# Counting a graph's edges into its adjacency matrix with steps instead of one-hot targets

### What is the reference?

```python
# x: (625, 512), 20000 edges src -> dst, sorted by dst
loops = jnp.arange(n); src, dst = concat(src, loops), concat(dst, loops)
deg = segment_sum(ones, dst)                  # at least 1, by the loops
norm = rsqrt(deg)[src] * rsqrt(deg)[dst]
h = x @ W
x = segment_sum(h[src] * norm[:, None], dst) + b
```

### What does the change do?

A target tile D is no longer one-hot but a step over 126 places: ScalarE's Sign gives -1 or +1 in one pass, VectorE's compare gives 0 or 2. Neighbouring places of the counts then differ by twice the one-hot count, and the turning product takes the differences with a matrix `unstep` that has 0.5 and -0.5 on two diagonals (a constant added to all places drops out). ScalarE now makes three of the four D, VectorE one. Counts are copied out of PSUM unscaled; two more small products give the degree as a row and as a column, ScalarE takes the root of both, and VectorE takes the reciprocal and multiplies while it copies into C. The turning of a block moves ahead of the projection work between blocks.

```diff
--- before.py
+++ after.py
@@ -45,7 +45,7 @@
 LAST = NC + 2
 SW = NPAD + 2
 DW = NC + 1
-ACT_D = 2
+ACT_D = 3
 
 GE = 160
 GM, GT = 128, GE - 128
@@ -123,8 +123,13 @@
 
 
 
-        sqd = H[:, 1512:1512 + ACT_D * DW // 2].bitcast(BF16).rearrange("p (r n) -> p r n", r=ACT_D)
+        step_i = XT[:, 0:NCH * DW].bitcast(I32)
+        step_at = G[:, 640:640 + NCH * DW // 2].bitcast(F16).rearrange("p (t n) -> p t n", t=NCH)
+        step16 = G[:, 960:960 + DW // 2].bitcast(BF16)
+        unstep = H[:, 2392:2392 + NC]
+        disr = [H[0:NC, 1512 + b * DW:1512 + (b + 1) * DW] for b in range(2)]
         S = H[:, 0:RING * SW // 2].bitcast(BF16).rearrange("p (r n) -> p r n", r=RING)
         D = H[:, RING * SW // 2:RING * (SW + DW) // 2].bitcast(BF16).rearrange("p (r n) -> p r n", r=RING)
         assert RING * (SW + DW) // 2 <= 1512
@@ -138,7 +143,7 @@
         ew = 2 * EG - 1
         ef = small[:, 0:2 * RING * ew].rearrange("p (s j g) -> p s j g", s=2, j=RING)
         blin_b = H[:, 640:640 + DIM]
-        ct = [FB[0:NC, b * NPAD:b * NPAD + N_NODES] for b in range(2)]
+        ct = [FB[0:DW, b * 628:b * 628 + GROUP + LAST] for b in range(2)]
         XTn = XT[:, :].rearrange("p (k n) -> p k n", k=KD)
         Hn = H[:, :].rearrange("p (c n) -> p c n", c=NCH)
         Gw = G[:, :].rearrange("p (k n) -> p k n", k=KD)
...
@@ -419,6 +424,7 @@
             link(nc.gpsimd.memset(ident[:, :], 0.0))
             nc.gpsimd.affine_select(out=ident[:, :], in_=ident[:, :], compare_op=ALU.not_equal, fill=1.0, base=0,
                                     pattern=[[-1, 128]], channel_multiplier=1).then_inc(s_ident, 1)
+            nc.gpsimd.iota(step_i, pattern=[[NC, NCH], [1, DW]], base=-1, channel_multiplier=0).then_inc(s_stepi, 1)
             nc.gpsimd.memset(ones[:, :], 1.0).then_inc(s_ones, 1)
             link(nc.gpsimd.memset(ones16[:, :], 1.0))
 
@@ -428,7 +434,15 @@
 
             link(nc.gpsimd.memset(loops[:, :], 0.0))
             nc.gpsimd.affine_select(out=ident16, in_=ident16, compare_op=ALU.not_equal, fill=1.0, base=0,
-                                    pattern=[[-1, NC]], channel_multiplier=1).then_inc(s_loops, 1)
+                                    pattern=[[-1, NC]], channel_multiplier=1)
+            link(nc.gpsimd.memset(step16, 2.0))
+            nc.gpsimd.affine_select(out=step16, in_=step16, compare_op=ALU.is_ge, fill=0.0, base=0,
+                                    pattern=[[-1, DW]], channel_multiplier=1).then_inc(s_loops, 1)
+            link(nc.gpsimd.memset(unstep, 0.0))
+            link(nc.gpsimd.affine_select(out=unstep, in_=unstep, compare_op=ALU.not_equal, fill=0.5, base=0,
+                                         pattern=[[-1, NC]], channel_multiplier=1))
+            nc.gpsimd.affine_select(out=unstep, in_=unstep, compare_op=ALU.not_equal, fill=-0.5, base=-1,
+                                    pattern=[[-1, NC]], channel_multiplier=1).then_inc(s_unstep, 1)
             nc.gpsimd.memset(G[:, 1024:1024 + 4 * GE], 0.0).then_inc(s_winz, 1)
 
             pool.wait_ge(s_blk, NCH)
@@ -544,37 +558,33 @@
                 lo_g = act.value_load(ranges[0:1, 0, t:t + 1], min_val=0, max_val=EG - 1)
                 length = act.value_load(ranges[0:1, 1, t:t + 1], min_val=1, max_val=EG)
                 base = act.value_load(ranges[0:1, 2, t:t + 1], min_val=0, max_val=NCH * EG)
-                even = t * NC - t % 2
                 with act.Fori(0, length) as u:
-                    act.wait_ge(s_dhot, (base + u) * ACT_D + ACT_D)
-                    act.sem_inc(s_go, 1)
-                    for j in range(ACT_D):
-                        near = nc.scalar.activation(sqd[0:NC, j, :], iota[0:NC, even:even + DW], ACT.Square,
-                                                    bias=ef[0:NC, 1, j, bass.ds(lo_g + u, 1)], scale=-1.0)
-                    near.then_inc(s_near, 1)
-                    act.wait_ge(s_near, base + u + 1)
                     for j in range(ACT_D):
                         act.wait_ge(s_used, (base + u) * RING + j + 1)
-                        nc.scalar.activation(D[0:NC, j, :], sqd[0:NC, j, :], ACT.Relu, bias=ones[0:NC, 0:1], scale=-1.0).then_inc(s_dhot, 1)
+                        nc.scalar.activation(D[0:NC, j, :], step_at[0:NC, t, :], ACT.Sign, bias=ef[0:NC, 1, j, bass.ds(lo_g + u, 1)],
+                                             scale=-1.0).then_inc(s_dhot, 1)
+            def root_degree(t):
+                act.wait_ge(s_deg, t + 1)
+                if t >= 2:
+                    act.wait_ge(s_A, t - 1)
+                nc.scalar.activation(disr[t % 2], P[0:NC, 2 * (t % 3) + 1, 128:128 + DW], ACT.Sqrt, bias=ones[0:NC, 0:1]).then_inc(s_sq, 1)
 
             target_onehots(0)
             sqrt_var()
-            def into_c(t):
-                b0, cols = 2 * (t % 3), slice(t * NC, (t + 1) * NC)
-                act.wait_ge(s_turned, t + 1)
-                nc.scalar.activation(C[0:NC, 0:4, cols], P[0:NC, b0, 0:4 * NC].rearrange("p (m n) -> p m n", m=4), ACT.Copy)
-                nc.scalar.activation(C[0:NC, 4, cols], P[0:NC, b0 + 1, 0:NC], ACT.Copy).then_inc(s_A, 1)
 
             for t in range(NCH):
                 if t < NCH - 1:
                     target_onehots(t + 1)
-                    if t > 0:
-                        into_c(t - 1)
+                if t > 0:
+                    root_degree(t - 1)
                 b0 = 2 * (t % 3)
                 act.wait_ge(s_blk, t + 1)
-                nc.scalar.activation(dis_c[0:NC, t:t + 1], P[0:NC, b0 + 1, LAST - 1:LAST], ACT.Sqrt, bias=ones[0:NC, 0:1]).then_inc(s_sq, 1)
+                if t >= 2:
+                    act.wait_ge(s_turned, t - 1)
+                nc.scalar.activation(ct[t % 2][:, 0:GROUP], P[0:DW, b0, 0:GROUP], ACT.Copy)
+                nc.scalar.activation(ct[t % 2][:, GROUP:GROUP + LAST], P[0:DW, b0 + 1, 0:LAST], ACT.Copy).then_inc(s_ct, 1)
                 if t == 0:
 
                     act.wait_ge(s_wmid, 1)
@@ -584,12 +594,7 @@
                     nc.scalar.activation(wr_T[:, :, 0:15], P[:, 7, 0:KD * 15].rearrange("p (k o) -> p k o", k=KD), ACT.Copy).then_inc(s_wmidc, 1)
                 else:
                     copy_chunk(t - 1, 6)
-                act.wait_ge(s_disc, t + 1)
-                if t >= 2:
-                    act.wait_ge(s_turned, t - 1)
-                nc.scalar.activation(ct[t % 2][:, 0:GROUP], P[0:NC, b0, 0:GROUP], ACT.Copy, scale=dis_c[0:NC, t:t + 1])
-                nc.scalar.activation(ct[t % 2][:, GROUP:N_NODES], P[0:NC, b0 + 1, 0:NC], ACT.Copy, scale=dis_c[0:NC, t:t + 1]).then_inc(s_ct, 1)
-            into_c(3)
+            root_degree(NCH - 1)
             copy_chunk(4, 6)
             act.wait_ge(s_h0, 1)
             nc.scalar.activation(h0[0:NC, 0:4, :], P[0:NC, 7, :].rearrange("p (c n) -> p c n", c=4), ACT.Copy).then_inc(s_h0c, 1)
@@ -695,35 +700,40 @@
             def count_block(t):
 
                 b0 = 2 * (t % 3)
-                odd = t % 2
                 if t >= 3:
                     pe.wait_ge(s_A, t - 2)
                 length = pe.value_load(ranges[0:1, 1, t:t + 1], min_val=1, max_val=EG)
                 base = pe.value_load(ranges[0:1, 2, t:t + 1], min_val=0, max_val=NCH * EG)
 
-                nc.tensor.matmul(P[0:NC, b0, 0:4 * NC], ident16, loops[0:NC, 0:4 * NC], start=True, stop=False, skip_group_check=True)
-                nc.tensor.matmul(P[0:NC, b0 + 1, 0:LAST], ident16, loops[0:NC, 0:LAST], start=True, stop=False, skip_group_check=True)
+                w = GROUP - t * NC
+                nc.tensor.matmul(P[0:DW, b0, 0:4 * NC], step16[0:NC, :], loops[0:NC, w:w + 4 * NC], start=True, stop=False, skip_group_check=True)
+                nc.tensor.matmul(P[0:DW, b0 + 1, 0:LAST], step16[0:NC, :], loops[0:NC, w + 4 * NC:w + 4 * NC + LAST],
+                                 start=True, stop=False, skip_group_check=True)
                 with pe.Fori(0, length) as u:
                     for j in range(RING):
                         pe.wait_ge(s_onehot, (base + u) * RING + j + 1)
                         if j < ACT_D:
-                            pe.wait_ge(s_dhot, (base + u) * ACT_D + ACT_D + j + 1)
-                        hot = D[0:NC, j, odd:odd + NC]
-                        nc.tensor.matmul(P[0:NC, b0, 0:GROUP], hot, S[0:NC, j, 0:GROUP], start=False, stop=False, skip_group_check=True)
-                        nc.tensor.matmul(P[0:NC, b0 + 1, 0:LAST], hot, S[0:NC, j, GROUP:GROUP + LAST],
+                            pe.wait_ge(s_dhot, (base + u) * ACT_D + j + 1)
+                        nc.tensor.matmul(P[0:DW, b0, 0:GROUP], D[0:NC, j, :], S[0:NC, j, 0:GROUP], start=False, stop=False, skip_group_check=True)
+                        nc.tensor.matmul(P[0:DW, b0 + 1, 0:LAST], D[0:NC, j, :], S[0:NC, j, GROUP:GROUP + LAST],
                                          start=False, stop=False, skip_group_check=True).then_inc(s_used, 1)
 
-                w = GROUP - t * NC
```

(59 more changed lines are left out.)

### What does the profiler show before the change?

One profiled execution on the slowest core, in us unless ns is written; L12 is line 12 of the kernel. 1 busy time (PEld: TensorE's weight loads), 2 busy tenths in 40 slices (PEclk: granted clock), 3 DMA queues, 4 the chain that ended last, 5 costly groups with the idle time before them and its releaser, 6 DMA issues.

```text
span 602.5 us, 9948 instructions
## 1 busy us (share of the span) xinstructions
PE 533.4 (89%) x3110; PEld 284.4 (47%) x3110; DVE 191.6 (32%) x600; ACT 160.6 (27%) x548; POOL 62.2 (10%) x87
## 2 busy tenths in 40 slices
PE   1867887889999999999799999999998999878883
PEld 1534554634345647544454555555553364334432
DVE  5997778382431020036752010111111011101100
ACT  1667778302111101100221122222222042202210
POOL 3000000012000000000002222221112102112011
PEclk9979999999999999999889999999999999999999
DMA  6159910100201001022679989999999999999990
GB/s 122 14 204 430 427 54 1 35 0 0 79 10 71 0 0 70 0 89 92 220 278 383 424 348 422 419 424 423 425 426 419 418 427 415 419 423 429 418 399 23
DMA packets 25214, 145.79 MB, mean 242 GB/s; under 512 B 10335, under 2 KB 12585, under 8 KB 16738
## 3 DMA queue, kind: packets, MB, share of 16 engines
q1 hardware_dynamic: 21986, 142.91, 58.6%
q0 software_dynamic: 3200, 2.50, 2.0%
HBM read 142.38 MB, written 4.72 MB: 244 GB/s over the span
## 4 chain that ended last, share of the span: by engine, by line
PE 58%; DMA 19%; DVE 8%; ACT 6%; issue 5%; ACTq 2%; POOL 1%; SPq 0%; DVEq 0%; POOLq 0%
DMA w<-in_L_ffn_W 18%; PE P L1033 12%; PE P L977 11%; PE P L858 9%; PE P L868 7%; PE P L877 4%; ACT H L558 3%; ACT H L552 3%; PE P L712 2%; PE P L996 2%; DVE stats L1175 2%; DMA XT<-normed_rows,C 1%; PE P L821 1%; PE P L820 1%; PE P L817 1%
## 5 line engine op out<-in xcount | busy, mean ns | idle before, releaser
L977 PE MATMUL P<-w,H 128*64 128x512 f32 x480 | 109.2, 603 | 13.4 <-DMA w<-in_L_ffn_W 13.4
L1033 PE MATMUL P<-w,FB 128*64 128x256 f32 x1024 | 116.0, 382 | 5.4 <-DMA w<-in_L_ffn_W 5.4
L644 ACT ACTIVATE FB<-P,FB 128x64 f32<-128x64 f32 x256 | 54.2, 360 | 147.2 <-PE P L996 147.2
L1033 PEld LDWEIGHTS P<-w,FB 128*64 128x64 f32 x1024 | 72.0, 137 | 43.7 <-issue 10.6
L1435 DVE COPY H<-P 128x512 f32<-128x512 f32 x32 | 22.1, 692 | 217.0 <-PE P L977 217.0
L712 PE MATMUL P<-H 125*125 125x500 bf16 x176 | 59.6, 416 | 18.5 <-ACT H L558 18.0
L977 PEld LDWEIGHTS P<-w,H 128*64 128x64 f32 x480 | 35.0, 139 | 79.0 <-issue 62.7
L1157 DVE TENSOR_SCALAR H<-iota,small 125x626 bf16<-125x626 f16 x176 | 60.0, 380 | 14.1 <-issue 8.9
L858 PE MATMUL P<-G,XT 128*125 128x512 f32 x120 | 52.0, 593 | 0.0
L712 PEld LDWEIGHTS P<-H 125*125 125x125 bf16 x176 | 25.2, 143 | 44.4 <-ACT H L558 30.9
L868 PE MATMUL P<-C,H 125*128 125x313 f32 (+1 forms) x160 | 42.4, 426 | 0.0
(11 more groups left out here) (297 smaller groups left out, 443.3 us busy)
## 6 DMA issues: line engine op xcount, KB each, us to landing
w<-in_L_ffn_W SPq DMA_DIRECT2D x62, 2048.0 KB, 28.0
G<-in_L_gnn_W SPq DMA_DIRECT2D x3, 1024.0 KB, 5.3
xs<-in_x SPq DMA_DIRECT2D x1, 1120.0 KB
out<-xs SPq DMA_DIRECT2D x5, 224.0 KB
normed_rows<-xn SPq DMA_DIRECT2D x5, 224.0 KB
G<-in_L_ffn_W SPq DMA_DIRECT2D x1, 1024.0 KB, 5.0
C<-in_L_ffn_W SPq DMA_DIRECT2D x1, 1024.0 KB, 5.0
xs<-in_L_ffn_W SPq DMA_DIRECT2D x1, 1024.0 KB, 7.0
```

The costliest lines, as they stand in the source:

```text
L644: g = nc.scalar.activation(hT[:, m, :], P[:, 3 + rd, c * SA:(c + 1) * SA], ACT.Gelu, bias=bT[b][:, m:m + 1])
L977: mm = nc.tensor.matmul(P[g * SA:(g + 1) * SA, h, :], xT[b][:, k, :], w1a[k][:, h, g], start=(k == 0), stop=(k == KD - 1))
L1033: mm = nc.tensor.matmul(P[g * SA:(g + 1) * SA, 7, 0:256], hT[:, m, :], w2_sb[b][:, m, g * 256:(g + 1) * 256], start=False, stop=(m == MH - 1))
```

### How fast was the old version?

| what | value |
| --- | --- |
| median of 3 runs | 604.44 us (603.6 to 606.24) |
| the profiled execution's time | 604.25 us |
| its span | 602.5 us |
| TensorE matmul busy | 533.4 us, 89% of the span |
| VectorE busy | 191.6 us, 32% |
| ScalarE busy | 160.6 us, 27% |
| DMA moved | 145.79 MB, mean 242 GB/s |

### What happened to the run time?

Run time went down by 1.6%.

The changed kernel took 595.40 us (median of 4 runs, 594.13 to 596.69) against 604.53 us before; the ratio is 0.9838, with a 95% interval of 0.9801 to 0.9875. It is faster by 1.6%. The profiled execution has a span of 593.2 us against 602.5 us.

The account below looks back on a forecast made before the run. ScalarE's two-pass target tiles were taken to bound the counting step, then VectorE; 604.4 - 11.8 (loop) + 1.4 (start about 0.9, end about 0.5) = 594.0 us, range 588.5 to 600.5.

Parts of the forecast that it names:

- the end of the counting: Behind the last block's counting: the forecast put down a cost of about 0.5 us.
- What bounds the step: Counting loop: ScalarE's two-pass target tiles and wait for its own work set the 1.71 us step, VectorE close behind.
- The new step: Counting loop after the change: VectorE becomes the bound, 1.46 less 0.16 is 1.30, taken as 1.40 us with loop and semaphore costs.
- How many steps gain: Counting loop: about 38 of 44 steps save 0.31 us, 11.8 us; the rest are blocks' first steps or paced by TensorE.
- The start: Ahead of the counting: one more conversion and a split edge copy cost about 0.9 us.
- Block ends: Between blocks: VectorE's multiplying copies should lie under TensorE's work, seven turning matmuls instead of five; nothing counted.
- The strongest way to be wrong: Block ends: table reloads, VectorE's copies and longer turning delay five blocks by 4 us each, 612 us; chance of slower 0.06.

### Why was the prediction right, and where its terms were off?

The prediction was a gain of 10.4 us, to 594.0 us; the kernel went from 604.5 to 595.4 us. The direction, the range and the mechanism held. In the trace the matrix is ready 9.44 us earlier. The terms of the sum were off in size: the loop gained 2.4 us less than forecast, while the start, the ends of blocks and the end of the counting cost 1.45 us less. That the total came within 1.0 us of the trace is partly luck.

**What bounds the step: right, and shown.** The prediction took the step of 1.71 us for ScalarE's series of two passes for each of two target tiles, with a wait for itself between. With the series of two passes put back into the changed kernel (two target tiles on ScalarE, and a bias column on the second pass as before), the step was 1.72 us again in the third block and most of the fourth, and the product that needs the matrix started at 112.67 us, as before; the time was 0.9995 of before (0.9963 to 1.0026). So the main cause of the measured gain is the shorter counting loop, in which ScalarE's target tiles no longer take two passes in series: the counting of the five blocks fell from 71.78 to 62.39 us, 9.39 us of the 9.44 us by which the matrix is ready earlier. Part of that needs the second edit of the loop, the target tile moved from VectorE to ScalarE: with single passes but two target tiles on each engine the counting took 67.77 us, and VectorE, with six compares a step and no gaps, held the step at 1.50 us. So the single pass gave 4.0 us, and the moved tile 5.4 us more.

**The new step: right in size, from a base that was read too low.** It was put at 1.40 us: 1.46 us for a step that VectorE paced, less 0.16 us for the compare taken off it, and 0.10 us for loop costs. In blocks 3 to 5 most steps take 1.33 to 1.47 us, and VectorE's instructions follow one another almost without a wait. But the 1.46 us were not VectorE's alone. In the chain before, three matmuls of TensorE stand between the two starts on VectorE, at 42.37 and 43.83 us:

```profile
42.78 0.42 PE P L712
43.26 0.21 PE P L712
43.52 0.21 PE P L712
```

VectorE's own six compares take 1.50 us, and its five take 1.34 us (four starts of 0.29 to 0.30 us and one of 0.16 us); the other 0.04 us of the 1.38 us are waits at the loop's end. The chain of the changed kernel runs over VectorE's and ScalarE's tiles by turns. When the last target compare was moved from VectorE to ScalarE as well, the step fell to about 1.33 us, which shows that VectorE was the bound and not ScalarE, but by only some 0.06 us over the ring's waits between the engines.

**How many steps gain: mis-sized.** The prediction let 38 of 44 steps gain 0.31 us, 11.8 us in all; it was 9.39 us. The 26 steps of the last three blocks gained 7.61 us, 0.29 each, close to the forecast. The 18 steps of the first two blocks gained 1.78 us, 0.10 each. The prediction named steps that TensorE paces, but held them for few. In the second block TensorE takes its tiles 0.52 us apart, not 0.27, until the twelfth tile after the change and the ninth before it. The chain of the changed kernel shows it as one matmul behind the other:

```profile
39.72 0.42 PE P L718
40.25 0.41 PE P L718
40.77 0.26 PE P L718
```

The granted clock in this stretch, from 34.76 to 41.3 us, reads 0.54 (the lower level, 1.2 GHz, for most of it), after a stretch from 28 to 34 us in which TensorE had been busy 1.86 of 6 us. The lower clock lasts until 5.9 us behind the block's first tile here (34.76 to 40.7 us) and 4.6 us before the change (35.28 to 39.9 us), so that more tiles are slow after it. A step of four such tiles takes 2.1 us, in the kernels before and after and in all four variants with another loop. The first block starts in the same way, with eight slow tiles before the change and nine after; the trace's record of the clock begins only at 19.5 us before and 20.3 us after, where these tiles end, so the cause of that start is not shown. The rest is that TensorE's slow tiles cost the kernel before little: ScalarE kept its pace of 1.72 us through them, but for one step of 1.87 us in the first block and of 1.93 and 1.78 us in the second, and TensorE then caught up with it in steps of 1.45 to 1.73 us. So most of these steps had less than 0.31 us to gain.

**The start: mis-sized.** A cost of 0.9 us was put down for one more conversion and a split copy of the edges. ScalarE's register loads that need the block ranges did come 0.40 us later in the chain (12.54 against 12.14 us), but the first counting matmul came only 0.04 us later (15.66 against 15.62 us), since the first target tile now needs one pass and not two. With the two passes put back it came at 16.00 us. The forecast left out that the change shortens the same path it lengthens.

**Block ends: right, with a small gain that was not forecast.** The prediction counted nothing here, as VectorE's new copies into the matrix should lie under TensorE's work. The four gaps between blocks shrank from 17.11 to 16.59 us, mostly the second (3.31 to 2.69 us). At the end of the second, third and fourth block, TensorE's matmuls now follow each other up to the next block's first tile with no wait over 0.1 us; before, TensorE waited there for 0.9, 0.3 and 0.3 us. So VectorE's work does lie under TensorE's, as in the chain at the third block's end:

```profile
66.06 0.98 PE P L736 x8
67.04 0.88 PE P L749 x8
67.91 0.43 PE P L742 x4
```

At the end of the fourth block it does so only just. There the chain runs over VectorE, through a reciprocal over 126 columns, then copies, then register loads, to the next block's source tiles, and is back on TensorE in the fifth block's second step.

```profile
80.15 0.24 DVE H L1171
80.39 0.86 DVE H L1178
81.27 0.15 DVE dis_c L1179
...
82.55 0.30 DVEq L1165
```

At the end of the last block the forecast of 0.5 us was close: 8.59 us against 8.16, 0.43 us.

**The strongest way to be wrong did not come.** This was that ScalarE's Sign passes, alternating with its Sqrt and Copy, cost a reload of its function tables at each block's end, and that VectorE's new copies and the longer turning came on top, so that each of the five blocks lost 4 us. (The 612 us given for it leave out the 1.4 us that the forecast itself put down for start and end; with them it is 614 us.) ScalarE loads tables twice, 1.28 us each, in the profile before and in the one after, and neither load lies in the counting: they start at 0.79 us in both, and at 290.0 us before and 280.5 us after. The gaps between the blocks did not grow by 4 us.

### What carries over to other kernels?

In a ring of tiles that several engines fill, read for each of them what its idle time ends on. Here the engine that waited for its own earlier pass set the pace, and joining its two dependent passes into one was worth only what lay between its series and the next engine's own work (1.72 to 1.50 us a step; to about 1.38 us only with a tile moved as well). Multiply a gain per step only by the steps that this engine paces, and look at the first steps of each block separately: in two of the five blocks here TensorE started with tiles 0.52 us apart instead of 0.27. When a loop is put back to test a cause, compare the length of each instruction with the original first: here a bias operand left out made each second pass 92 ns shorter, the step 1.50 us instead of 1.72, and that test settled nothing about the old step.

### What did the runs show of the hardware?

- An activation of 126 bf16 columns took 392 ns with a column of SBUF as its bias and 300 ns without; a pair took 0.69 and 0.51 us. In the loop with two passes, the column on the second pass alone made the step 1.72 us instead of 1.50.
- VectorE's reciprocal of 125x126 f32 took 0.93 us, more than its product of 125x500 f32 out of PSUM with a tile in SBUF (0.67 us).
- The same VectorE loop, with six compares a step, took 1.50 us a step in blocks 3 and 4 and 1.63 to 1.72 us in block 5, with the difference all at the loop's end. With five compares block 5 was no slower than the others. This is not explained.
- In the first block TensorE's tiles also came 0.52 us apart until about 20 us. A profile's row shows a granted clock of 1.00 there, but the trace's record of the clock begins only at 19.5 us before and 20.3 us after, just where the tiles speed up, so this 1.00 is no reading.
